# Ternary feed-forward weights: signs and absolute sums on ScalarE, threshold and product on VectorE

**Trace summary.** One profiled execution on the slowest core, in us unless ns is written; L12 is line 12 of the kernel. 1 busy time (PEld: TensorE's weight loads), 2 busy tenths in 40 slices (PEclk: granted clock), 3 DMA queues, 4 the chain that ended last, 5 costly groups with the idle time before them and its releaser, 6 DMA issues.

```text
span 128.1 us, 3187 instructions; the slowest of 8 cores (123.3 to 128.1 us)
## 1 busy us (share of the span) xinstructions
PE 99.8 (78%) x1352; PEld 85.2 (67%) x1352; DVE 94.6 (74%) x171; ACT 54.9 (43%) x90; POOL 46.0 (36%) x48
## 2 busy tenths in 40 slices
PE   0099402999839999896997979997999999959920
PEld 0099302989738899892674766765867989949920
DVE  0269999977998578554978884999976965557682
ACT  4341050267740765427325653345547884017200
POOL 8300994070300002000016899970030077920321
PEclk9999965579986999888578888888888888888886
DMA  2999999930000000000000000000000000000004
GB/s 80 213 243 293 285 345 290 292 110 5 0 3 5 5 0 0 0 5 3 0 0 0 5 0 0 5 0 0 5 0 5 0 5 0 0 0 0 8 0 164
DMA packets 7086, 7.59 MB, mean 59 GB/s; under 512 B 1664, under 2 KB 6144, under 8 KB 7072
## 3 DMA queue, kind: packets, MB, share of 16 engines
q1 hardware_dynamic: 6800, 7.13, 18.8%
q10 hardware_dynamic: 272, 0.26, 0.9%
HBM read 6.86 MB, written 0.52 MB: 58 GB/s over the span
## 4 chain that ended last, share of the span: by engine, by line
PE 49%; DVE 28%; POOL 7%; issue 6%; DMA 4%; ACT 3%; POOLq 0%; DVEq 0%
PE pair L540 7%; PE big L284 7%; PE pair L284 6%; PE pair L427 6%; POOL w1q L1189 5%; PE big L297 5%; DMA heads_a<-in_wqk 4%; PE pair L297 4%; DVE e_max L961 4%; DVE heads_a L969 3%; PE pair L355 3%; DVE v_mean L833 2%; DVE abs_sum L986 2%; PE big L458 2%; DVE w1q L1000 2%
## 5 line engine op out<-in xcount | busy, mean ns | idle before, releaser
L1167 POOL TENSOR_TENSOR rstd<-rstd,minus_half 128x1 f32<-128x1 f32 x12 | 6.6, 580 | 50.6 <-DVE rstd L945 50.6
L612 ACT ACTIVATE heads_b<-pair 128x1024 f32<-128x1024 f32 x8 | 8.2, 1022 | 11.4 <-PE pair L476 11.4
L961 DVE TENSOR_REDUCE e_max<-big 128x16 f32<-128x1024 f32 x8 | 9.8, 1219 | 3.9 <-PE big L458 3.8
L476 PE MATMUL pair<-ident,heads_a 128*128 128x128 f32 x64 | 10.0, 309 | 2.3 <-ACT heads_a L718 0.8
L718 ACT ACTIVATE heads_a<-heads_a 128x1024 f32<-128x1024 f32 x8 | 8.4, 1055 | 7.8 <-DVE heads_a L969 7.7
L476 PEld LDWEIGHTS pair<-ident,heads_a 128*128 128x128 f32 x64 | 8.1, 155 | 5.2 <-issue 3.2
L458 PE MATMUL big<-v_kx,gate 32*64 32x256 f32 x128 | 10.5, 451 | 1.2 <-ACT vx_bd L612 1.1
L969 DVE TENSOR_TENSOR heads_a<-big,e_max 128x1024 f32<-128x1024 f32 x8 | 9.8, 1222 | 0.2
L540 PE MATMUL pair<-w2q,w_lo 128*128 128x256 f32 x32 | 8.8, 311 | 0.0
L540 PE MATMUL pair<-w2q,w_hi 128*128 128x256 f32 x32 | 8.6, 304 | 0.0
L284 PE MATMUL pair<-w_hi,T_lo 128*128 128x256 f32 x8 | 2.3, 378 | 7.5 <-DVE w_lo L840 7.5
(11 more groups left out here) (150 smaller groups left out, 290.3 us busy)
## 6 DMA issues: line engine op xcount, KB each, us to landing
w_raw<-in_w SPq DMA_DIRECT2D x2, 1024.0 KB, 11.3
xT_in<-in_xt SPq DMA_DIRECT2D x2, 256.0 KB, 5.0
decay<-in_c_decay SPq DMA_DIRECT2D x1, 512.0 KB, 8.5
cT_in<-in_ct SPq DMA_DIRECT2D x2, 256.0 KB, 6.6
x_in<-in_x SPq DMA_DIRECT2D x2, 256.0 KB, 8.2
out<-x_b SPq DMA_DIRECT2D x4, 128.0 KB, 1.9
heads_a<-in_wqk ACTq DMA_DIRECT2D x1, 256.0 KB, 5.2
heads_a<-in_wqk SPq DMA_DIRECT2D x1, 256.0 KB, 6.0
```

The costliest lines, as they stand in the source:

```text
L476: mm = eng.transpose(banks[n][r][:, q // 2, q % 2 * P:(q % 2 + 1) * P], flat[:, at:at + P], ident[:, :])
L612: return eng.activation(o, a, ACT.Copy)
L961: eng.tensor_reduce(e_max[n][:, heads], score_rows(half), AX.X, ALU.max).then_inc(S["xm"], 1)
```

**Timings so far.**

| | before |
|---|---|
| median of 3 runs | 129.72 us |
| the profiled execution: its time | 130.13 us |
| its span, slowest core | 128.1 us (cores 123.3 to 128.1) |
| PE busy | 99.8 us, 78% |
| DVE busy | 94.6 us, 74% |
| ACT busy | 54.9 us, 43% |
| POOL busy | 46.0 us, 36% |
| chain that ended last | PE 49%, DVE 28%, POOL 7%, issue 6%, DMA 4%, ACT 3% |

**Reference program.**

```python
def absmean_quant(w):
    scale = jnp.mean(jnp.abs(w))
    mask = (jnp.abs(w) >= scale * 0.7).astype(w.dtype)
    return jnp.sign(w) * mask                      # -1, 0, 1

# x: 64 x 64 x 256; three post-norm layers, one after the other
x = layernorm(x + retention(x))                    # 16 heads, gate, output projection
x = layernorm(x + cross_attention(x, ctx))         # 32 query heads, 8 key heads, softmax
w1_q, w2_q = absmean_quant(w1), absmean_quant(w2)  # 1024 x 256 and 256 x 1024
x = layernorm(x + gelu(x @ w1_q.T + b1) @ w2_q.T + b2)
```

**Change tried.** ScalarE takes over two passes over each weight: `Sign` of the raw weight, written to the tile of the ternary weight, and `Abs` in place with a running sum. VectorE's sums and GpSimd's eight comparisons are dropped, the threshold -t with them. VectorE's ternary pass stays, as `(|raw| >= t) * sign`. The new passes of the first weight stand before `value_parities(0)` in ScalarE's order, those of the second before `squares(1)`.

```diff
+            def weight_signs(k):
+                raw, o = ((w1_raw, w1q), (w2_raw, w2q))[k]
+                landed(eng, ("w1_in", "w2_in")[k])
+                eng.activation(o[:, :, :].rearrange("p a b -> p (a b)"), raw, ACT.Sign).then_inc(S["w_sign"], 1)
+
+            def weight_sizes(k):
+                raw = (w1_raw, w2_raw)[k]
+                eng.wait_ge(S["w_sign"], k + 1)
+                eng.activation(raw, raw, ACT.Abs, accum_out=abs_sum[:, k:k + 1]).then_inc(S["w_abs"], 1)
...
             query_parities(0)
+            weight_signs(0)
+            weight_sizes(0)
             value_parities(0)
...
             squares(0)
             value_parities(1)
+            weight_signs(1)
+            weight_sizes(1)
             squares(1)
...
-            def weight_sums(k):
-                name, raw = (("w1_in", w1_raw), ("w2_in", w2_raw))[k]
-                landed(eng, name)
-                eng.tensor_reduce(abs_sum[:, k:k + 1], raw, AX.X, ALU.add, apply_absolute_value=True)\
-                   .then_inc(S["w_abs"], 1)
...
-                eng.tensor_scalar(thr[:, 0, :], big[:, 3, 0, 0:2], 0.7, None, ALU.mult).then_inc(S["w_thr"], 1)
-                eng.wait_ge(S["w_thr"], 1)
-                eng.tensor_scalar(thr[:, 1, :], thr[:, 0, :], -1.0, None, ALU.mult).then_inc(S["w_thr"], 1)
+                eng.tensor_scalar(thr[:, :], big[:, 3, 0, 0:2], 0.7, None, ALU.mult).then_inc(S["w_thr"], 1)
...
-                eng.wait_ge(S["w_le"], 4 * k + 4)
-                eng.scalar_tensor_tensor(out=o, in0=raw, scalar=thr[:, 0, k:k + 1], in1=o,
-                                         op0=ALU.is_ge, op1=ALU.subtract).then_inc(S[f"w_quant{k + 1}"], 1)
+                eng.wait_ge(S["w_thr"], 1)
+                eng.scalar_tensor_tensor(out=o, in0=raw, scalar=thr[:, k:k + 1], in1=o,
+                                         op0=ALU.is_ge, op1=ALU.mult).then_inc(S[f"w_quant{k + 1}"], 1)
...
-            weight_sums(0)
-            weight_sums(1)
             input_low("cT", 0)
...
-            compare(0, 0)
-            compare(0, 1)
-            compare(0, 2)
-            compare(0, 3)
-            compare(1, 0)
-            compare(1, 1)
-            compare(1, 2)
-            compare(1, 3)
             norm_rstd(0, 2, 0)
```

More of the change, by code:

```diff
@@ L139, in build @@
         abs_sum = sb("abs_sum", [P, 2])
-        thr = sb("thr", [P, 2, 2])
+        thr = sb("thr", [P, 2])
         minus_half = sb("minus_half", [P, TP * KC * HC])
@@ L204, in build @@
             kv_in pick_in wo_in gn_in ones_in wfc_in b1_in w1_in w2_in bias_in x_store
-            w_hi w_lo w_glo w_late w_zero w_gn w_mean w_abs w_abs_all w_thr w_le w_quant1 w_quant2
+            w_hi w_lo w_glo w_late w_zero w_gn w_mean w_abs w_abs_all w_thr w_sign w_quant1 w_quant2
             xTh xTl q k q_swap k_swap q_terms k_terms q_rot k_rot q_par g th gp v v_par r rm av sqd yg gate_wd gate_bd
@@ L1182, in gelu_low @@
                    .then_inc(S["hs"], 1)
[L1184 to L1190, removed]
             def zero_cross():
```

**After the run.** The kernel now needs 5.6% less time.

The kernel after the change takes 122.69 us (median of 4 runs, 122.6 to 122.89), the kernel before beside it 129.99 us (129.4 to 130.5): ratio 0.944, 95% interval 0.938 to 0.949. In the later series of the experiments the same pair gave 122.75 against 128.96 us, ratio 0.951 (0.944 to 0.959). In some executions, of either kernel, the granted clock of some cores is lower and the time longer; the times of the experiments are medians without these slow runs. In the profiled execution of the kernel before, cores 0 and 1 ran TensorE at about 0.81 of its clock from some 51 us on; what follows compares core 4 of it (span 126.6 us), which did not, with core 0 after (120.8 us), the slowest there.

A forecast was written before the change was run, and what follows sets the result against it. It took VectorE's sums holding TensorE, VectorE's wait for GpSimd, and TensorE's busy time behind that as the bounds. 129.7 us less 1.2 (sums) and 0.8 (ternary pass) gave 127.7 us, range 126.2 to 129.1.

The forecast's parts named there:

- The decay products 1.45 us earlier, TensorE 1.2 us: At 31 us, without VectorE's sums, decay products start about 1.45 us earlier; TensorE, also needing value parities, gains 1.2 us.
- The first ternary pass ends 2.6 us earlier: At 78.5 us, VectorE's 2.22 us wait for GpSimd goes and its 2.77 us pass shortens: ends about 2.6 us earlier.
- Only 0.8 of it reaches the feed-forward layer: Behind the first ternary pass, TensorE has independent work for 16.74 of 18 us, so only 0.8 us was expected through.
- No term for TensorE's clock: The forecast sum held only 1.2 and 0.8 us of gains; no size was given for a change in TensorE's clock.
- Four passes of ScalarE for nothing: ScalarE's sign and size passes, about 4 us per weight, fit gaps of 6.73 and 5.29 us; nothing counted.
- the way to a slower time: Sign or Abs needs an unloaded table; two 1.28 us loads in the second gap, near 130.6 us; over 1% slower 0.06.
- GpSimd's work itself as the cost: Follow-up rival: GpSimd's work slows VectorE or lowers TensorE's clock; with idle comparisons over 125.5 us; no chance given.

**Why the direction was right and the size wrong.**

The kernel became faster by 7.3 us (129.99 to 122.69), and by 6.2 us in a second series; the prediction was 2.0 us, 127.7, with a range down to 126.2. The main cause has two parts of about equal size. First, VectorE no longer waits for GpSimd's comparisons before the first ternary pass: 2.57 us ahead of the pass and 0.31 us in the pass itself, with 0.2 to 0.9 given back later; with this part alone the kernel took 126.18 us against 128.96. Second, VectorE no longer makes the sums; with this part alone it took 126.21 us against 128.96. Only 0.81 us of that is VectorE's freed time. The rest, some 1.9 us, goes with TensorE's clock, which before the change fell to half for a longer stretch on cores that were among the slowest: from core 4 of the profiled execution before (126.6 us) to the slowest core after (120.8 us), the two stretches that it slowed became 2.73 us shorter. A core that fell for a short stretch in both kernels gained nothing there (softmax stretch 14.00 us on core 2 before, 13.99 on core 0 after).

- **The decay products 1.45 us earlier, TensorE 1.2 us: too much.** Both start 0.8 us earlier after the gate product. VectorE's subtraction ahead of them (the low part of the context), which now starts at 33.45 us, took 1.35 us instead of 0.68, beside a subtraction that GpSimd makes from 32.98 to 34.26 us. The prediction put two instructions side by side that were apart before. On all eight cores it took 1.34 to 1.36 us in the five profiled kernels in which VectorE does not make the sums, and 0.68, behind GpSimd's, in the three in which it does. The Trainium skill (SBUF — State Buffer, "Who interferes with whom") has a VectorE instruction with two SBUF inputs contend with a GpSimd instruction that reads SBUF, and the later one blocked; the row agrees, since VectorE's ends 0.54 us after GpSimd's.
- **The first ternary pass ends 2.6 us earlier, as its wait for GpSimd is gone: right in mechanism, 2.9 measured.**
- **Only 0.8 of it reaches the feed-forward layer, as TensorE is busy 16.74 of the 18 us behind: the step that failed on the path.** That row was core 0's, where the granted clock was 0.81; on core 4, granted 1.00 there, TensorE was busy 14.04 and VectorE 16.08 us of the same 18. On either core VectorE runs from the ternary pass to the next norm without a wait, in 11.69 and 11.68 us before and 11.70 after (core 0), so the busy share hid what VectorE's own timeline showed. All 2.9 us arrive at that norm, and 2.0 to 2.7, by core, at the low part of its result, from which the feed-forward layer starts. With the ternary part alone changed, and VectorE's sums left in place, 2.8 us came off the kernel's time.
- **No term for TensorE's clock: the step that was missing.** The prediction read pauses of TensorE as lost time alone. With the sums alone moved, 0.8 us of VectorE time was freed and the time fell by 2.75 us. With 18 unread products put into two of TensorE's pauses of the kernel before, and nothing else touched, it took 126.5 us against 128.02 in a run beside it and 128.96 in earlier ones; the products behind the pauses then ran at full clock on all eight cores. The longer fall (granted clock 0.66 to 0.72 from 34 to 44 us) stood on two of the six cores of the kernel before that are not at 0.81, and on six of eight with the ternary part alone changed; in four profiled executions without VectorE's sums, the change among them, no core had it. The time of the slowest core is what is measured, and before the change all eight cores fell to the lower clock in the softmax stretch, afterwards three of eight in one execution and four in another.
- **Four passes of ScalarE for nothing: right.** A pass over 2048 elements took 1.91 us and the running sum 0.19 more; both pairs ended before TensorE's results came, and no further table was loaded, so the table loads that the prediction had as the way to a slower time did not occur.
- **GpSimd's work itself as the cost is out.** With GpSimd's eight comparisons made all the same and nobody waiting for them, the changed kernel took 123.38 us, 0.6 above the change alone.

Open: what decides whether a core loses the clock behind a pause. The pause of 1.32 us in front of the second score block is the same on cores that then lose the clock and on cores that keep it, and with a pause of 0.67 to 1.23 us ahead of the decay products five of eight cores still lost it after the change. The runs show that filling both pauses keeps the clock there on all eight, not what decides where they stay empty.

**What to carry to other kernels.**

Before a gain is cut down because "TensorE is busy behind it", read the timeline of the engine that is freed for idle times behind the change, and TensorE's busy time on a core at full clock: here a busy share of 16.74 of 18 us at a clock of 0.81 hid that VectorE, which had no idle time there, was the limit. A pause of TensorE can cost twice, itself and the lower clock of the products behind it, so price both from rows at each clock, and on the slowest core. A comparison that another engine makes for a mask is a wait; a form that lets one pass need only early operands (sign and magnitude) removes it.

**What the runs showed of the hardware that was not expected.**

- Eighteen products whose result nobody reads made the kernel before 1.5 to 2.5 us faster (126.5 us, against 128.02 and 128.96 without them).
- In one execution the cores of the kernel before stood at different clocks: from 56 to 68 us core 2 at 0.86, core 4 at 0.72; the softmax stretch took 14.00 and 15.63 us. From 80 to 98 us cores 0 and 1 stood at 0.81, cores 2 and 3 of the same die at 1.00.
- VectorE's subtraction took 1.35 us beside GpSimd's and 0.68 us alone; the ternary pass took 2.77 us where it began with a GpSimd comparison and 2.34 us within a run of them (core 3 of the change with idle comparisons). GpSimd paid too: on core 0 before, the four comparisons beside the pass took 7.33 us, the four ahead of it 6.20. What decides who pays was not tried by itself.
